# A two-layer vision transformer with mixtures of experts: routing tables from bf16 one-hot products with block and row numbers in two column groups

### Which function is being tuned?

```python
h = tokens(x)                                       # (32, 65, 192)
h = h + attn0(layernorm(h))                         # strided causal mask
# experts of layer 0: 8 experts, the best one of each token
probs = softmax(xt @ Ws + bs); routes = argmax(probs); prob_max = max(probs)
h = gelu(einsum('td,edf->etf', xt, W1) + b1[:, None, :])
y = einsum('etf,efd->etd', h, W2) + b2[:, None, :]
out = take_along_axis(y, routes[None, :, None], axis=0)[0] * prob_max[:, None]
...                                                 # fake-quantized attention
# experts of layer 1: 4 experts, the best two of each token
gate_scores = softmax(x @ Wg.T + bg)
top2_val, top2_idx = top_k(gate_scores, 2)
combine = (one_hot(top2_idx, E) * top2_val[..., None]).sum(axis=-2)
h = relu(einsum('btd,edf->ebtf', x, W1) + b1); y = einsum('ebtf,efd->ebtd', h, W2) + b2
ff = einsum('ebtd,bte->btd', y, combine)
```

### What does the change do?

The constants and the counts that the routing products read are kept in bf16 too, and so are the one-hots. A token's number is split: the table's first column group holds the number of its tile (`tile_no`), the second its row plus 1 (`row_value`), and the number is put together after the product. The one-hots of a tile's rows come from one compare for each tile instead of one for 8 or 9 tiles. Four copies at the kernel's start fill the bf16 constants.

```diff
-               ("token_no", 2 * TILES), ("spare_no", max(NT0, NT1))):
+               ("row_value", 1), ("spare_no", max(NT0, NT1))):
...
+    put("row_value", 1.0 + r[:, None])
...
+        BEFORE_H, ONES_H, ROW_NO_H = (sb(n, [P, P], BF16) for n in ("before_bf16", "ones_bf16", "row_no_bf16"))
+        BLOCK_NO_H = sb("block_no_bf16", [P, 2 * TILES, max(NT0, NT1)], BF16)
...
             v.wait_ge(loaded["first"], 16 * 5)
             v.wait_ge(set_up, 2)
+            v.tensor_copy(BEFORE_H[:, :], K("before"))
+            v.tensor_copy(ONES_H[:, :], K("ones"))
+            v.tensor_copy(ROW_NO_H[:, :], K("row_no"))
+            v.tensor_copy(BLOCK_NO_H[:, :, :], K("tile_no")[:, 0:2 * TILES].unsqueeze(2)
+                          .broadcast_to([P, 2 * TILES, max(NT0, NT1)]))
...
         def one_hot_rows(v, k, a, b):
-            row = g_row[:, k * TILES + a:k * TILES + b].unsqueeze(2).broadcast_to([P, b - a, P])
-            number = K("row_no").unsqueeze(1).broadcast_to([P, b - a, P])
-            return v.tensor_tensor(g_rows[k][:, a:b], row, number, ALU.is_equal)
+            return [v.tensor_scalar(g_rows_h[k][:, t], ROW_NO_H[:, :], g_row[:, k * TILES + t:k * TILES + t + 1], None,
+                                    ALU.is_equal) for t in range(a, b)][-1]
...
-                v.tensor_tensor(hot[2], hot[0], hot[1], ALU.add).then_inc(r_onehot, 1)
+                v.tensor_tensor(counted, hot[0], hot[1], ALU.add).then_inc(r_onehot, 1)
...
-            at = g_at[:, 0:n * tiles].rearrange("p (n a) -> p n a", n=n)
-            chain.link(v.tensor_tensor(at, g_tile[:, 0:n].unsqueeze(2).broadcast_to([P, n, tiles]),
+            inside = g_in_h[:, 0:n * tiles].rearrange("p (n a) -> p n a", n=n)
+            at = g_at_h[:, 0:n * 2 * tiles].rearrange("p (n w a) -> p n w a", n=n, w=2)
+            chain.link(v.tensor_tensor(inside, g_tile[:, 0:n].unsqueeze(2).broadcast_to([P, n, tiles]),
                                        K("tile_no")[:, 0:tiles].unsqueeze(1).broadcast_to([P, n, tiles]), ALU.is_equal))
-            chain.link(v.tensor_tensor(at, at, K("token_no")[:, 0:n].unsqueeze(2).broadcast_to([P, n, tiles]), ALU.mult))
+            v.tensor_tensor(at[:, :, 0], inside, BLOCK_NO_H[:, 0:n, 0:tiles], ALU.mult)
+            v.tensor_scalar(at[:, :, 1], inside, K("row_value"), None, ALU.mult).then_inc(r_placed, 1)
...
-            v.tensor_copy(TOKEN[:, 0:tiles], PS[:, 3, 0:tiles]).then_inc(r_done, 1)
-            chain.link(v.scalar_tensor_tensor(g_spare[:, 0:tiles], PS[:, 3, 0:tiles], 0.0, K("spare_no")[:, 0:tiles],
+            high, low = g_high[:, 0:tiles], PS[:, 3, tiles:2 * tiles]
+            chain.link(v.tensor_scalar(high, PS[:, 3, 0:tiles], float(P), None, ALU.mult))
+            v.tensor_tensor(TOKEN[:, 0:tiles], high, low, ALU.add).then_inc(r_done, 1)
+            chain.link(v.scalar_tensor_tensor(g_spare[:, 0:tiles], low, 0.0, K("spare_no")[:, 0:tiles],
                                               ALU.is_equal, ALU.mult))
-            v.tensor_tensor(RESULT[:, 0:tiles], PS[:, 3, 0:tiles], g_spare[:, 0:tiles], ALU.add).then_inc(r_done, 1)
+            chain.link(v.tensor_tensor(high, high, g_spare[:, 0:tiles], ALU.add))
+            v.tensor_tensor(RESULT[:, 0:tiles], high, low, ALU.add).then_inc(r_done, 1)
...
-            pe.matmul(PS[:, 0, 0:TILES * E], K("before"), g_onehot[2][:, 0:TILES * E], start=True, stop=True)
-            pe.matmul(PS[:, 1, 0:TILES * E], K("ones"), g_onehot[2][:, 0:TILES * E], start=True, stop=True)\
+            pe.matmul(PS[:, 0, 0:TILES * E], BEFORE_H[:, :], g_counted_h[:, 0:TILES * E], start=True, stop=True)
+            pe.matmul(PS[:, 1, 0:TILES * E], ONES_H[:, :], g_counted_h[:, 0:TILES * E], start=True, stop=True)\
                 .then_inc(r_counted, 1)
...
-                        mm = pe.matmul(PS[:, 3, 0:tiles], g_rows[k][:, t], g_at[:, i * tiles:(i + 1) * tiles],
+                        n = IMAGES if t == CLS else P
+                        mm = pe.matmul(PS[:, 3, 0:2 * tiles], g_rows_h[k][0:n, t],
+                                       g_at_h[0:n, i * 2 * tiles:(i + 1) * 2 * tiles],
                                        start=i == 0, stop=i == (TOP0, TOP1)[layer] * TILES - 1)
```

More of the change, by code:

```diff
@@ L136, in shape_constants @@
     put("row_no", np.broadcast_to(r, (P, P)))
-    token = (1 + (np.arange(2)[:, None] * TILES + np.arange(TILES)) * P)[None] + r[:, None, None]
-    put("token_no", (token * valid[:, None]).reshape(P, -1))
+    put("row_value", 1.0 + r[:, None])
     put("spare_no", 1 + TOP1 * ROWS_X + P * np.arange(max(NT0, NT1)) + r[:, None])
@@ L258, in build @@
         g_exp, g_prob, g_eq, g_pick, g_off = [area(TILES * E0) for _ in range(5)]
-        g_onehot = [area(TILES * E0) for _ in range(3)]
+        g_onehot = [area(TILES * E0) for _ in range(2)]
+        g_counted_h = area(TILES * E0 // 2).bitcast(BF16)
         g_scan = area(TILES * E0)
@@ L265, in build @@
         g_slot, g_row, g_tile = [area(2 * TILES) for _ in range(3)]
-        g_at = area(2 * TILES * max(NT0, NT1))
-        g_rows = [a.rearrange("p (t r) -> p t r", t=TILES) for a in (shared[:, 0:TILES * P], area(TILES * P))]
+        g_in_h = area(TILES * max(NT0, NT1)).bitcast(BF16)
+        g_at_h = area(2 * TILES * max(NT0, NT1)).bitcast(BF16)
+        g_rows_h = [a.bitcast(BF16).rearrange("p (t r) -> p t r", t=TILES)
+                    for a in (shared[:, 0:TILES * P // 2], area(TILES * P // 2))]
+        g_high = area(max(NT0, NT1))
         g_spare = area(max(NT0, NT1))
@@ L683, in rows_placed @@
         def rows_placed(layer, n):
-            return r_placed, (0, TOP0)[layer] * len(ROW_PARTS) + n
+            return r_placed, (0, TOP0 * len(ROW_PARTS) + 1)[layer] + 1 + n
         def one_hot_rows(v, k, a, b):
-            row = g_row[:, k * TILES + a:k * TILES + b].unsqueeze(2).broadcast_to([P, b - a, P])
-            number = K("row_no").unsqueeze(1).broadcast_to([P, b - a, P])
-            return v.tensor_tensor(g_rows[k][:, a:b], row, number, ALU.is_equal)
+            return [v.tensor_scalar(g_rows_h[k][:, t], ROW_NO_H[:, :], g_row[:, k * TILES + t:k * TILES + t + 1], None,
+                                    ALU.is_equal) for t in range(a, b)][-1]
         def r_vector(v, chain, layer):
@@ L705, in r_vector @@
             lg, ex_, pr, eq, pk, off = LG[:, :, 0:E], grid(g_exp), grid(g_prob), grid(g_eq), grid(g_pick), grid(g_off)
-            hot = [grid(a) for a in g_onehot]
+            hot, counted = [grid(a) for a in g_onehot], grid(g_counted_h)
             v.wait_ge(lg_taken, TILES * (layer + 1))
@@ L728, in r_vector @@
             if top == 2:
-                v.tensor_tensor(hot[2], hot[0], hot[1], ALU.add).then_inc(r_onehot, 1)
+                v.tensor_tensor(counted, hot[0], hot[1], ALU.add).then_inc(r_onehot, 1)
             else:
-                v.tensor_copy(hot[2], hot[0]).then_inc(r_onehot, 1)
+                v.tensor_copy(counted, hot[0]).then_inc(r_onehot, 1)
             v.wait_ge(r_counted, 2 * layer + 1)
```

### What does the profiler show before the change?

How to read it: one execution, slowest core, us unless ns; L and a number is a source line. 1 busy time by engine, 2 the same in 40 slices (tenths; PEclk the granted TensorE clock), 3 DMA queues, 4 the chain that set the end, 5 groups by cost and what they waited for, 6 DMA issues and landing times. The chain is left out here.

```text
span 924.6 us, 19854 instructions
## 1 busy us (share of the span) xinstructions
PE 759.8 (82%) x6137; PEld 665.4 (72%) x6138; DVE 476.2 (52%) x1541; ACT 302.6 (33%) x833; POOL 366.2 (40%) x538
## 2 busy tenths in 40 slices
PE   3988788846999996989978999998739999999900
PEld 2766566626999985778766878887729999999900
DVE  2666466543122224887864699996263122222177
ACT  1222223210333322454523566664100433333300
POOL 0343334312344422333303588887111344444251
PEclk9999899855999995897976699996555999999965
DMA  6333631103566622100001112222003666666334
GB/s 208 104 102 118 181 125 44 35 12 102 167 180 180 178 78 75 40 16 16 3 2 19 18 37 49 59 60 67 12 23 96 174 180 177 180 181 183 102 105 111
DMA packets 84441, 87.80 MB, mean 95 GB/s; under 512 B 41649, under 2 KB 69450, under 8 KB 84236
## 3 DMA queue, kind: packets, MB, share of 16 engines
q1 hardware_dynamic: 71644, 66.74, 26.9%
q0 software_dynamic: 5760, 13.77, 4.6%
q10 hardware_dynamic: 6960, 6.32, 2.5%
HBM read 67.89 MB, written 14.21 MB: 89 GB/s over the span
## 5 line engine op out<-in xcount | busy, mean ns | idle before, releaser
L933 ACT ACTIVATE scratch<-banks,scratch 128x128 f32<-128x128 f32 x360 | 99.6, 376 | 204.7 <-PE banks L910 201.7
L919 PE MATMUL banks<-w_sb,scratch 128*128 x720 | 132.5, 334 | 0.0
L919 PEld LDWEIGHTS banks<-w_sb,scratch 128*128 128x128 f32 x720 | 115.4, 190 | 7.0
L880 POOL DMA_INDIRECT results<-scratch,result_of x60 | 59.2, 987 | 152.3 <-DVE scratch L954 148.4
L954 DVE TENSOR_TENSOR scratch<-banks,rows_sb 128x192 f32<-128x192 f32 x60 | 21.5, 358 | 180.8 <-PE banks L919 180.8
L904 PE MATMUL banks<-scratch,w_slots 128*128 128x128 f32 x720 | 91.5, 277 | 0.0
L494 ACT ACTIVATE scratch<-banks 96x256 f32<-96x256 f32 (+3 forms) x117 | 42.2, 374 | 143.0 <-PE banks L384 73.1
L872 POOL DMA_INDIRECT scratch<-tokens,token_of x60 | 58.5, 975 | 76.0 <-issue 48.6
L904 PEld LDWEIGHTS banks<-scratch,w_slots 128*128 128x128 f32 x720 | 86.5, 194 | 0.0
L1170 ACT ACTIVATE scratch<-banks,scratch 96x260 f32<-96x260 f32 (+3 forms) x97 | 53.2, 602 | 56.6 <-PE banks L1070 26.2
L389 PE MATMUL banks<-w_small_sb,scratch 96*128 96x192 f32 (+5 forms) x272 | 61.2, 372 | 5.3 <-DVE h_tok L560 4.2
(11 more groups left out here) (266 smaller groups left out, 1485.8 us busy)
## 6 DMA issues: line engine op xcount, KB each, us to landing
w_slots<-in_w SPq DMA_DIRECT2D x60, 288.0 KB
w_slots<-in_w SPq DMA_DIRECT2D x180, 96.0 KB
w_sb<-in_w SPq DMA_DIRECT2D x12, 576.0 KB, 4.1
scratch<-in_x_feat SPq DMA_DIRECT2D x16, 384.0 KB, 3.0
tokens<-x_tok SPq DMA_DIRECT2D x17, 192.0 KB
scratch<-results ACTq DMA_DIRECT2D x16, 192.0 KB, 2.6
scratch<-scratch ACTq DMA_DIRECT2D x16, 168.0 KB, 2.4
tokens<-x_tok SPq DMA_DIRECT2D x17, 96.0 KB
```

What stands on the lines that cost most here:

```text
L880: g.indirect_dma_start(out=y_dram, out_offset=bass.IndirectOffsetOnAxis(ap=RESULT[:, k - 4:k - 3], axis=0), in_=YG[t % 2], in_offset=None) ...
L919: mm = pe.matmul(PS[:, 6 + k2, 0:D], HIDT[k2][:, k], W2[:, bass.ds(e, 1), k].rearrange("p a d -> p (a d)"), start=k == 0, stop=k == FFK - 1)
L933: last = act.activation(HIDT[k2][:, n], PS[:, 2 + 2 * k2 + n // PAIRS_FF, n % PAIRS_FF * P:(n % PAIRS_FF + 1) * P], func, bias=bias[k2][:, ...
```

### How fast was the old version?

| | before |
|---|---|
| time, median of 3 runs | 929.27 us (927.49 to 931.09) |
| the profiled execution's own time | 926.46 us |
| its span | 924.6 us |
| TensorE matmul busy | 759.8 us (82%) |
| VectorE busy | 476.2 us (52%) |
| ScalarE busy | 302.6 us (33%) |
| GpSimd busy | 366.2 us (40%) |
| mean granted clock of TensorE | 0.86 |

### What was predicted before the run?

It took the serial routing stages' fp32 table products to lie on the path that sets the end. Savings of 4.4 + 8.7 + 1, less 0.5 and 2, made 11.6 us: predicted 917.5 us, between 913 and 923.

### Faster or slower?

Change in run time: -1.4%.

| | before | after |
|---|---|---|
| time, median of 5 runs | 929.27 us (927.49 to 931.09) | 916.06 us (910.64 to 917.87) |
| ratio | | 0.9857, 95% interval 0.9824 to 0.9890 |
| the profiled execution's own time, its span | 926.46, 924.6 us | 910.64, 908.5 us |
| TensorE matmul, VectorE busy | 759.8, 476.2 us | 738.7, 478.1 us |

The account below looks back on a forecast made before the run.

Parts of the forecast that it names:

- the price of a bf16 product: Token table, both routing stages: 0.15 to 0.2 us each at the low clock, about 6 us for 34, 3 for 17.
- the start of the experts: Expert stages: weights, requested from 216.79 in the first layer, come early enough for a start 5 us sooner.
- The main cause: Both routing stages: fp32 table products, 7.45 and 14.72 us, lie on the path; each two-pass product becomes one bf16 pass.
- The two terms: Token table products in routing: some 4.4 us saved in the first layer and 8.7 in the second.
- One compare for each tile: VectorE's one-hot rows in routing: bf16 operands should make up for each instruction's fixed cost; counted as nothing.
- The counting products: Two counting products in routing: they halve as well, saving perhaps 1 us in both layers together.
- the table's arithmetic: Routing's token table: the second column group and the two-step sums add about 0.5 us in all.
- The set-up: Kernel start: four copies before the pipeline's first copy take about 2 us, and nothing hides them.
- the clock would behave as before: From table to expert stages: warming products keep their distance from the gathers, so the clock stays as before; no size given.
- The rival that the forecast had named: Routing compares cost 0.3 us a tile, adding 8 us; late weights, low clock and set-up give back all: 931 us; slower 0.02.

### Why was the prediction right, and the step that missed?

The forecast was 917.5 us, 11.8 less than before; measured were 916.06, 13.2 less. The way and the cause were right; the price of a bf16 product was wrong by a factor of three and more, the start of the experts was misjudged, and that the total came so near is in part luck.

**The main cause.** The products that make the token table were fp32, lay wholly on the path, and are now bf16. From the first compare of the one-hots to token_of, the table of token numbers for which the gathers wait, layer 1 went from 16.24 to 6.78 us and layer 0 from 8.98 to 3.97, 14.5 us together. With only the table's operands put back to fp32, and all else of the change kept, the kernel took 931.98 us, 1.0036 of the kernel before (0.9997 to 1.0075), and the stretches 17.63 and 9.88 us. That these products bounded the stage was read rightly from TensorE's unbroken row of passes, which VectorE waited 10.57 us for at its end.

**The step that missed: the price of a bf16 product.** The forecast took 0.15 to 0.2 us for each at the low clock (granted 0.50, which is 1.2 GHz), "about 6 us" for 34 of them, starting from the 105 ns that one bf16 weight load lasts. But such loads overlap: in the changed kernel a load lasts 0.10 to 0.14 us and a product 0.21 to 0.26, and yet the products are 0.06 us apart in layer 1 (9 in 0.72 us, the last 0.24 to 0.26 of it) and 0.04 in layer 0, 2 us for 34. So it was not the products, but VectorE's compares that set the new length: TensorE waited 0.6 to 0.8 us for each next group of them. The two terms came out at 5.0 and 9.5 us where 4.4 and 8.7 had been put. With the right price, and the products still taken to set the length, they would have been put at 6.8 and 12.7 (an estimate: 7.45 and 14.72 us less 17 products of 0.04 and 34 of 0.06), so a product priced too high and a pace of VectorE that was not seen offset each other for the most part.

Issued twice over, as many passes as fp32 had, the products made the stretches 0.05 and 0.18 us longer: the number of passes was the wrong ruler. An fp32 pass pays 0.22 us, the same for 24 and for 72 columns that are multiplied. That it is the weights that it waits for is seen in two other groups of fp32 products in the kernel before, both at the granted clock of 0.50 and with 4 columns multiplied, the first with 128 columns of weights (96*128 in the row), the second with 32:

```profile
677.16 1.02 PE L1597 MATMUL banks<-w_small_sb,scratch 96*128 96x4 f32 x4 [0.47 <-ACT scratch L1650]
...
679.50 0.38 PE L1597 MATMUL banks<-w_small_sb,scratch 96*32 96x4 f32 x4 [0.31 <-ACT scratch L1650]
```

A bf16 product's distance follows the columns that are multiplied, 48 or 72. The Trainium skill, in "TensorE: Matmul & The Clock Gate", section "Weight-path perf modes", says that loads of 128 columns of weights are done in the fast way for every type but fp32. The traces agree that there is a jump between the types, 0.22 us for an fp32 pass and 0.04 to 0.06 for a bf16 one; that this way of loading is what makes it was tried by no run. The same page of the Trainium skill, in its section "Back-to-back issue gap", gives columns / 1.2 ns for an isolated product at the low clock. By that I estimate 40 ns for 48 columns and 60 for 72; the trace agrees, with 41 and 59.

**One compare for each tile.** Counted as nothing, it costs 1.1 us. Its 34 instructions took 5.62 us, 0.165 each, where four large fp32 ones took 4.90. With the large form put back, and a bf16 result, the stretches of layer 1 and layer 0 were 0.73 and 0.36 us shorter. In fp32 the small compare cost 0.20 us, so the type saves 0.03 of it, and the rest is hardly touched by it. The Trainium skill's "VectorE: DVE Perf Modes" says under "The TRN2 errata" that a source in SBUF costs a fixed time once for each instruction. The trace agrees: a multiplication of 1,224 bf16 elements by a scalar took 0.53 us, at whose pace 128 elements would take 0.06, and each small compare took 0.165.

**The counting products and the table's arithmetic.** Put at 1 us saved and 0.5 lost. The counts saved 1.6 us (1.50 to 0.72 and 1.23 to 0.42). Putting the number together in two steps did cost something: token_of was written 0.11 us behind the last product before, and 0.34 behind it in layer 1 and 0.45 in layer 0 after, 0.6 us in all, some 0.1 of it because VectorE was still busy in layer 0; the 14.5 above are net of it. In layer 1 0.3 of it came back, as the two multiplications of 1,224 bf16 elements took 1.2 us together in place of the one of 1.43. So about 0.3 us were lost.

**The set-up.** Put at 2 us, measured at 1.12 (11.52 to 12.64): the copy of 1,224 columns took 0.79 us, half of what the pace of the pipeline's first copy, 192 columns in 0.26 us, would make it. Whether it still stands in the time at the stage's end is open. From the end of the loads to the first routing instruction it was 188.4 us before and 188.5 after, but the stage differs by more than that between executions: it took 185.8 to 189.9 us in four further profiles, all with the same set-up.

**The start of the experts.** That the clock would behave as before was right in layer 1 (0.79 and 0.77 granted over the 8 us from the last product of the table) and better in layer 0, where the kernel before ran its first block's products at the low clock (2.76 us for 12 passes, now 1.60). That the weights were requested early enough missed. The requests wait for the experts' numbers, which VectorE computes behind the compares, so within the stage they came forward by only 0.4 us in either layer, and token_of by 5.8 and 10.6. The forecast had looked at the first request of layer 0, at 216.79, and its own 4.4 us already put token_of ahead of that.

In layer 0 little came of it. The first expert product stood 7.19 us behind token_of, and before 7.97; its gathers had met the weights before the change as well (4.91 us from the second one's issue to its use, now 4.11), and only the second block waited 0.6 us for its weights. In layer 1 the gathers used to find the first requests over. Now they move together with the weights: a gather took 4.55 us to its use instead of 2.82, and the first expert product came 7.24 us behind token_of instead of 5.52. With the experts' numbers computed ahead of the table it came after 6.05 us, and the stage was 1.3 us shorter. So 1.8 us of the gain are given back in layer 1, some 1.3 of them to this meeting of transfers; how much one meeting costs varies, since with each product issued twice the gather took 3.4 us although the requests stood where they stand in the changed kernel.

**Summed up.** Routing -16.3 us, of which the table makes -14.5; set-up +1.1, if it stands in the time in full; experts -1.1 and +1.8: about -14.5, inside the interval of the measured difference (0.9824 to 0.9890, 10 to 16 us). What the two spans differ by beyond that, 1.6 us, lies mostly where nothing was changed: loads that came 0.8 us earlier and an attention of layer 0 that was 1.0 us shorter. The rival that the forecast had named, compares of 0.3 us for each tile that give it all back, fell: they took 0.165.

### What carries over to other kernels?

Small products with a new set of weights each were paid by the weight load here, and in fp32 that load was not hidden (0.22 us a pass, whatever was multiplied): where the values are whole numbers that bf16 holds exactly, or can be split into two that it does (here a tile and a row number, in two column groups), the type can be worth far more than the half of the passes. The duration of one load or product is not its price; what counts is how far apart they start in a row. Then look at who paces the stage next, here VectorE, for which one large compare was still cheaper than nine small ones. And when a table comes forward, ask which transfers used to be over by then: layer 1's first gathers here now meet the weights, which are asked for by numbers that are computed behind the compares.

### What was not expected of the hardware?

- At the granted clock of 0.50, fp32 passes with 128x128 weights were 0.22 us apart with 24, 36, 48 and 72 columns; bf16 ones 0.04 us with 48 and 0.06 with 72. Four fp32 passes with 128 columns of weights took 1.02 us, four with 32 columns 0.38.
- VectorE's multiplications of 1,224 elements: 1.43 us for two fp32 tensors, 0.80 for two bf16 ones, 0.53 for a bf16 one with a scalar, 0.85 for an fp32 one with a scalar. The Trainium skill's "VectorE: DVE Perf Modes", section "The perf-mode tier table", has these as one, two, four and two elements a cycle, and they come in that order here.
- A gather of 128 rows took 2.8 us from its issue to its use where the last weight request had ended 3 us before, and 3.4 to 4.9 us where weights were asked for beside it.
